# LayerNorm work exchanged between VectorE and GpSimd, and border copies moved to two hardware queues in four parts

### What is the reference?

```python
h = (x - x.mean(1)) / sqrt(x.var(1) + 1e-6)              # over the 96 channels
V, QK = conv1x1(h, Wv, bv), conv1x1(h, Wqk, bqk)
q, k, v = windows_of_8x8(roll(concat(QK, V), -4, -4))    # 3 heads of 32
attn = softmax(q * SCALE @ k.T + bias + MASK)
out = roll(windows_back(attn @ v), 4, 4)
conv = depthwise_5x5(reflect_pad(V, 2), Wdw) + bdw
x = x + conv1x1(conv + out, Wp, bp)
t = (x - x.mean(1)) / sqrt(x.var(1) + 1e-5)              # over the 96 channels
x = x + q_acc(q_mul(relu(q_linear(t, W1, b1))) @ q_mul(W2).T + q_mul(b2))
```

### What was edited?

The border copies and the corner copies, the latter now in the same four chunks, are issued one half each by SP and by ACT, before ACT stores the first q and k; each chunk of `conv_halo` products waits for its own 14 copies alone. VectorE alone stores the convolution's groups. In the steps GpSimd takes the centring and scaling of the feed-forward input (`tc`, `h8`), and VectorE takes the normalisation of all units of x, one step later than GpSimd did; they are turned one step later than before, in the step after their normalisation (n-2), and `last_step` is one more where a band follows. VectorE measures both in one pass, after the row maximum in place of before the scores, and GpSimd raises both to the power -1/2 in one instruction of up to 8 columns.

```diff
-            return STEPS if nxt is None else max(STEPS, units_of(nxt) + 2)
+            return STEPS if nxt is None else max(STEPS, units_of(nxt) + 3)
...
+        def halo_copies(w):
+
+            own, other, side = 64 * w, 64 * (1 - w), 1 if w else -1
+            yield own, own + LAST_ROWS, -NB
+            yield own + 16, own + FIRST_ROWS, NB
+            yield own + 32, other + OUTER, side
+
+        def copy_borders(eng, w):
+
+            for k in range(2):
+                eng.wait_ge(s_st[k], 16 * UN // 2)
+            for c0 in range(0, C, CHUNK):
+                a, n = SLOTS * c0 + NB, SLOTS * CHUNK - NB
+                for to, of, shift in halo_copies(w):
+                    eng.dma_start(view(area, a, 16, (1, n), at=to), view(v_own, PAD + a + shift, 16, (1, n), at=of)
+                                  ).then_inc(s_halo[c0 // CHUNK], 16)
+                for to, of, shift in corner_copies(w):
+                    eng.dma_start(view(area, a, 4, (1, n), at=to), view(v_own, PAD + a + shift, 4, (1, n), at=of)
+                                  ).then_inc(s_halo[c0 // CHUNK], 16)
+
+        def corner_copies(w):
+
+            own, other, side = 64 * w, 64 * (1 - w), 1 if w else -1
+            yield own + 48, other + LAST_ROWS, side - NB
+            yield own + 52, other + OUTER, side + NB
+            yield own + 56, other + LAST_ROWS + 12, -NB
+            yield own + 60, other + FIRST_ROWS + 8, NB
...
                 sp.wait_ge(s_ve, units_of(wrap))
...
+                copy_borders(sp, 0)
...
                 def from_halo(g):
                     c0, n = groups[g]
-                    if g == 0:
-                        pe.wait_ge(s_corners, 1)
                     for chunk in range(C // CHUNK):
                         if c0 <= CHUNK * chunk <= c0 + n:
-                            pe.wait_ge(s_halo[chunk], 16 * 6)
+                            pe.wait_ge(s_halo[chunk], 16 * 14)
...
+                    if in_range(n - 2, nxt):
+
+                        pe.wait_ge(s_xn, n - 1)
                         free(6)
-                        turn(u, 6, nxt)
-                        reader[6] = s_xh, u + 1
+                        turn(n - 2, 6, nxt)
+                        reader[6] = s_xh, n - 1
...
             def body(band, wrap, nxt):
+                act.wait_ge(s_ve, units_of(wrap))
+                copy_borders(act, 1)
+
                 act.wait_ge(s_qk0, 1)
                 copy(q_s, ps[0:C, qk_bank(0), :], SCALE)
...
-                    if c1 is not None:
-                        dve.wait_ge(s_t, c1 + 1)
-                        statistics(t_ring[c1 % T_RING], 3 + c1 % 2, s_tlink, 2 * c1, EPS_TOK, s_tst)
                     if n < UN:
...
                         v.reduce_max(rowmax, p_s.rearrange("p a h j m -> p (a h j) m"), AX_X).then_inc(s_mx, 1)
+                    sources = []
+                    if c1 is not None:
+                        dve.wait_ge(s_t, c1 + 1)
+                        if c1 >= 3:
+                            dve.wait_ge(s_h8, c1 - 2)
+                        sources.append((0, t_ring[c1 % T_RING], 4))
+                    if in_range(n, nxt):
+                        dve.wait_ge(s_xin[n % XIN_RING], 16 * (n // XIN_RING + 1))
+                        if n >= 3:
+                            dve.wait_ge(s_xn, n - 2)
+                        sources.append((4, xin[n % XIN_RING], unit_of(n, nxt)[2]))
+                    if sources:
+                        measure(n % 3, sources, s_link, 2 * measured(n, nxt) - 2, s_stat)
...
-                    if c1 is not None:
-
-                        v.tensor_tensor(tc, t_ring[c1 % T_RING], meanvar[:, 3 + c1 % 2, :, 0:1].broadcast_to([128, 4, C]),
-                                        ALU.subtract).then_inc(s_tc, 1)
...
-                        v.tensor_tensor(h8[c1 % 2], tc, small[:, 3 + c1 % 2, 2, :].unsqueeze(2).broadcast_to([128, 4, C]),
-                                        ALU.mult, saturate=False).then_inc(s_h8, 1)
...
-                    if in_range(n, nxt):
-                        unit(n, n > BY_POOL, nxt, True)
...
+                    if in_range(n - 1, nxt):
+                        u = n - 1
+                        dve.wait_ge(s_rl, measured(u, nxt))
+                        if u >= XN_RING:
+                            dve.wait_ge(s_back, u + 1 - XN_RING)
+                        for t in range(unit_of(u, nxt)[2]):
+                            last = normalise(u, t)
+                        last.then_inc(s_xn, 1)
...
+                    unit = unit_of(n, nxt)[2] if in_range(n, nxt) else 0
+                    if c1 is not None or unit:
+                        rstd(n % 3, 4 if c1 is None else 0, 4 + unit, measured(n, nxt))
                     if back is not None:
                         pool.wait_ge(s_oe, back + 1)
                         gp.tensor_tensor(o_s, o_s, conv_tile(back), ALU.add).then_inc(s_oa, 1)
...
+                    if c1 is not None:
+                        if c1 >= 1:
+                            pool.wait_ge(s_h8, c1)
+                        gp.tensor_tensor(tc, t_ring[c1 % T_RING], meanvar[:, n % 3, 0:4, 0:1].broadcast_to([128, 4, C]),
+                                         ALU.subtract).then_inc(s_tc, 1)
+                        pool.wait_ge(s_tc, c1 + 1)
+                        pool.wait_ge(s_rl, measured(n, nxt))
+                        if c1 >= 2:
+                            pool.wait_ge(s_hp, c1 - 1)
+                        gp.tensor_tensor(h8[c1 % 2], tc, small[:, n % 3, 2, 0:4].unsqueeze(2).broadcast_to([128, 4, C]),
+                                         ALU.mult, saturate=False).then_inc(s_h8, 1)
```

More of the change, by code:

```diff
@@ L77, in build @@
         table = sb("table", [128, 4, HEADS, 64])
[L78 to L81, removed]
+        stats = sb("stats", [128, 3, 8, 6])
+        meanvar = sb("meanvar", [128, 3, 8, 2])
+        small = sb("small", [128, 3, 3, 8])
+        power, eps = sb("power", [128, 8]), sb("eps", [128, 8])
         def view(t, offset, parts, *dims, at=0):
@@ L164, in build @@
         s_link, s_rl, s_nm = sem("s_statistics_link"), sem("s_x_rstd"), sem("s_x_minus_mean_rstd")
-        s_xsub, s_xnp = sem("s_x_minus_mean"), sem("s_x_normal_pool")
         s_xh, s_wrapped = sem("s_xh"), sem("s_wrapped")
         s_v, s_ve = sem("s_v"), sem("s_v_stored")
-        s_corners, s_halo = sem("s_corners"), [sem(f"s_halo{k}") for k in range(C // CHUNK)]
+        s_halo = [sem(f"s_halo{k}") for k in range(C // CHUNK)]
         s_qk0, s_qk0_e = sem("s_first_qk"), sem("s_first_qk_stored")
-        s_cv = [sem("s_conv_even"), sem("s_conv_odd")]
-        s_ce = [sem("s_conv_stored_act"), sem("s_conv_stored_dve")]
+        s_cv, s_ce = sem("s_conv"), sem("s_conv_stored")
         s_mix = sem("s_edges_mixed")
@@ L180, in build @@
         s_xres = [sem(f"s_xres{k}") for k in range(2)]
-        s_pr, s_t, s_tst, s_tr, s_h8, s_hp, s_ht = (sem(f"s_{n}") for n in (
-            "projected", "t", "t_statistics", "t_rstd", "h8", "h_turned", "h_stored"))
-        s_tlink, s_tc = sem("s_t_statistics_link"), sem("s_t_centred")
+        s_pr, s_t, s_h8, s_hp, s_ht = (sem(f"s_{n}") for n in (
+            "projected", "t", "h8", "h_turned", "h_stored"))
+        s_tc = sem("s_t_centred")
         s_f1, s_y = sem("s_ffn1"), sem("s_y16")
@@ L295, in load_x @@
                 if u >= XIN_RING:
[L296 to L302, removed]
+                    sp.wait_ge(s_xn, u + 1 - XIN_RING)
+                    if not beside:
+                        sp.wait_ge(s_xna, u + 1 - XIN_RING)
                 sp.dma_start(flat(xin[u % XIN_RING]), xr[band * UNITS + u]).then_inc(s_xin[u % XIN_RING], 16)
@@ L337, in body @@
                 for n in range(last_step(nxt)):
-                    if n >= 1 and in_range(n + XIN_RING - 1, nxt):
-                        load_x(band + 1, n + XIN_RING - 1, True)
+                    if n >= 2 and in_range(n + XIN_RING - 2, nxt):
+                        load_x(band + 1, n + XIN_RING - 2, True)
                     load, store = chunks(n + 1)[0], chunks(n)[4]
@@ L471, in from_halo @@
                                       stop=(k == n - 1))
-                    last.then_inc(s_cv[g % 2], 1)
+                    last.then_inc(s_cv, 1)
                 pe.wait_ge(s_mats, 16 * 8)
@@ L481, in body @@
                 pe.wait_ge(s_qk0_e, 1)
-                for e in range(2):
-                    pe.wait_ge(s_ce[e], (len(groups) + 1 - e) // 2)
+                pe.wait_ge(s_ce, len(groups))
                 scores()
@@ L684, in body @@
                 store_k(qk_bank(0) + 1).then_inc(s_qk0_e, 1)
[L686 to L691, removed]
                 meet(act, "act")
@@ L765, in link, with measure @@
                 dve.wait_ge(s_setup_link, links[0])
-            def statistics(src, k, link_sem, base, eps, done, between=(None, None), n=4):
-                for t in range(n):
-                    last = v.bn_stats(stats[:, k, t, :], src[:, t, :])
```

(60 more changed lines are left out.)

84 lines of the change are left out of this document (22 added, 62 removed).

### Where does the old version spend its time?

One profiled execution on the slowest core, in us unless ns is written; L12 is line 12 of the kernel. 1 busy time (PEld: TensorE's weight loads), 2 busy tenths in 40 slices (PEclk: granted clock), 3 DMA queues, 4 the chain that ended last, 5 costly groups with the idle time before them and its releaser, 6 DMA issues. The chain is left out here.

```text
span 1214.4 us, 34644 instructions; the slowest of 8 cores (1203.9 to 1214.4 us)
## 1 busy us (share of the span) xinstructions
PE 853.5 (70%) x13965; PEld 665.0 (55%) x13965; DVE 707.5 (58%) x2412; ACT 646.2 (53%) x1291; POOL 545.8 (45%) x505
## 2 busy tenths in 40 slices
PE   0693489898846089888755368898875627788885
PEld 0663467676634077666643266566653426566663
DVE  0470048889862037888873005889885300389887
ACT  0182048777633037878644006978764400378874
POOL 3141037777743017767752104768773210145543
PEclk9998689889865599989875678989985567799986
DMA  9434511111112721112110641111111163011111
GB/s 288 117 91 70 97 44 52 54 41 61 60 33 49 118 50 54 48 41 61 60 46 27 97 70 54 42 54 61 47 55 53 33 100 67 15 28 42 41 41 53
DMA packets 39012, 76.36 MB, mean 63 GB/s; under 512 B 7168, under 2 KB 36040, under 8 KB 36672
## 3 DMA queue, kind: packets, MB, share of 16 engines
q1 hardware_dynamic: 36673, 59.65, 20.5%
q10 hardware_dynamic: 1152, 9.44, 2.4%
q0 software_dynamic: 1024, 5.01, 2.0%
HBM read 41.55 MB, written 12.58 MB: 45 GB/s over the span
## 5 line engine op out<-in xcount | busy, mean ns | idle before, releaser
L618 ACT ACTIVATE area<-ps 128x384 f32<-128x384 f32 (+4 forms) x449 | 227.4, 548 | 157.3 <-PE ps L589 63.0
L963 POOL TENSOR_TENSOR small<-small,power 128x4 f32<-128x4 f32 x157 | 189.1, 1204 | 196.9 <-DVE small L779 196.3
L618 ACT ACTIVATE kept<-ps 64x256 f32<-64x256 f32 (+3 forms) x384 | 187.8, 489 | 73.2 <-PE ps L573 30.6
L618 ACT ACTIVATE v_own<-ps 128x384 f32<-128x384 f32 (+5 forms) x152 | 81.2, 548 | 235.0 <-PE ps L469 217.8
L869 DVE COPY v_own<-ps 128x476 f32<-128x476 f32 (+2 forms) x29 | 18.8, 649 | 262.6 <-PE ps L469 262.6
L469 PE MATMUL ps<-area,conv_halo 64*64 64x68 f32 (+1 forms) x1536 | 62.3, 235 | 121.4 <-POOLq L996 121.4
L534 PE MATMUL ps<-area,w_s 96*128 96x512 f16 x192 | 82.5, 462 | 59.9 <-DVE area L901 57.2
L469 PEld LDWEIGHTS ps<-area,conv_halo 64*64 64x64 f32 x1536 | 55.7, 142 | 125.2 <-POOLq L996 122.0
L362 PE MATMUL ps<-ident_s,area 128*96 128x128 f32 x357 | 77.9, 358 | 61.5 <-DVE area L785 42.9
L1010 POOL TENSOR_TENSOR area<-area 128x768 f32<-128x768 f32 x64 | 94.9, 1483 | 51.4 <-DVE area L908 51.4
L370 PE MATMUL ps<-wv_s,win 97*64 97x96 f32 x1428 | 98.5, 292 | 25.7 <-ACT win L618 25.6
(11 more groups left out here) (73 smaller groups left out, 1730.4 us busy)
## 6 DMA issues: line engine op xcount, KB each, us to landing
kept<-in_xr SPq DMA_DIRECT2D x93, 192.0 KB, 2.4
area<-v_own SPq DMA_DIRECT2D x96, 151.9 KB, 6.3
area<-in_xw SPq DMA_DIRECT2D x64, 192.0 KB, 2.4
out<-area SPq DMA_DIRECT2D x64, 192.0 KB, 1.9
conv_own<-in_own ACTq DMA_DIRECT2D x4, 1536.0 KB, 17.1
area<-v_own POOLq DMA_DIRECT2D x32, 152.7 KB, 4.1
conv_halo<-in_halo ACTq DMA_DIRECT2D x4, 768.0 KB, 29.5
area<-in_pick SPq DMA_DIRECT2D x1, 480.0 KB
```

The source lines that it names most:

```text
L618: return nc.scalar.activation(o, i, ACT.Copy, scale=scale)
L963: return gp.tensor_tensor(small[:, k, 2, :], small[:, k, 1, :], power[:], ALU.pow)
```

### How fast was the old version?

| | |
|---|---|
| time, median of three runs | 1219.96 us |
| the profiled execution's own time, and its span | 1216.18 us, 1214.4 us |
| busy share of the span: PE, PEld | 70%, 55% |
| DVE, ACT, POOL | 58%, 53%, 45% |
| DMA share and rate from 385 to 423 us | 0.72, 108 GB/s |
| granted TensorE clock there, and from 455 to 600 us | 0.59, 0.92 |
| busy of 145 us from 455 to 600: PE, DVE, ACT, POOL | 126.70, 122.73, 113.54, 104.75 us |
| busy of 90 us from 600 to 690: PE, DVE, ACT, POOL | 50.31, 40.28, 32.11, 33.76 us |

### What was predicted before the run?

Three stretches, each bounded otherwise: convolution by awaited copies, steps after attention by the normalisation-turning-stores chain, attention steps by TensorE, 87% busy, waiting for scores. Gains of 64, 31 and 31 us, together 126, give 1094 us, range 1035 to 1165.

### Did it help?

Change in run time: -10.8%.

The changed kernel takes 1088.45 us (median of four runs, 1083.62 to 1095.88) where the kernel before takes 1219.53 us: a ratio of 0.892, 95% interval 0.886 to 0.898. 1094 us had been forecast.

The account below looks back on a forecast made before the run.

Parts of the forecast that it names:

- The convolution stage: Copies before halo products: the first chunk suffices and two queues carry the bytes, saving 16 us in each of four bands, 64 us.
- The steps after the attention: Steps following attention: normalisation comes a step ahead of the turning, gaining about 31 us.
- the 2 us a step and the 5 us: After attention: 2 us gained from each of some 6, 6 and 11 steps, one added 5 us step in three bands.
- The steps with attention: Attention steps: TensorE waits less for VectorE's scores, half a microsecond from each of 62 steps, 31 us.
- GpSimd had room: Attention steps: GpSimd was taken to have room; part of the 31 us term, with no size of its own.
- TensorE's wait would go: Attention steps: TensorE waits 13.5 us in 14 steps for scores; statistics before them move behind; part of the 31 us.
- VectorE would have less to do: Attention steps: VectorE loses two h8 instructions, one of 1.41 us, for four short ones; part of the 31 us.
- The strongest way to the other side: Four-engine corner copies lengthen convolution up to 20 us a band, GpSimd's work cancels step gains: about 1240 us; slower: 0.06.
- The 56 equal copies in place of about 32: Convolution copies, in the slower case: load on the busiest DMA engines if corner copies last as long as border copies.

### Why the kernel became faster, and where the prediction was right or wrong

The main cause is that the convolution no longer waits for the last of its copies. Before, its first halo product stood behind eight uncut corner copies on GpSimd's queue, 38.2 us after the first copy in the second band; now it needs only the 14 copies of its chunk, and products run while later chunks travel. The four stages fell from 268.8 to 210.5 us, 58 of 126 us, and as the median of the eight cores from 265.7 to 197.2 us. With the changed copies but a wait for all of them, the stages took 277.5 us and nothing was gained. With the copy part alone the kernel took 1152.7 us, with the rest alone 1151.4 us. The second cause is that a unit's normalisation and its turning no longer stand in one step; for the most part it makes the 48 us gained after the attention.

**The convolution stage: right in mechanism and near in size.** Forecast were 64 us, from the first chunk sufficing and from two queues that carry the bytes faster. Both are shown, the second only for cut corners. With all copies cut, ordered and on one queue the stages took 229.8 us, so the second queue is worth 19 of the 58 us on the slowest core and 33 of the 68 us on the median core. Two queues for the borders with the corners left whole on GpSimd's queue gave 296.8 us, worse than the 282.1 us of the copies as before (296.4 and 268.9 us on the median core). Forecast was that the DMA engines would be 90% busy and the copies end 36 us after they start. In the first band they were 92% busy and the last wait for a copy ended 27.9 us after the first copy, in the second 78% and 40.8 us: right as an average at best. Why the second band is slower, on every core of the changed kernel, stays open.

**The steps after the attention: the mechanism right, the size too small.** Forecast were 31 us, 2 us a step less the cost of 5 us for one step more in three bands; measured were 48.3 us. Normalising and turning a unit stood in one step, and TensorE's turning waited 42.9 us for VectorE's normalisation over the run; with a step between them it waits for it no more. The mis-sized terms are the 2 us a step and the 5 us: six steps of the second band fell from 53.3 to 35.9 us, 2.9 us a step, and what follows the last of them, with the step that was added, took 5.0 us where it had taken 5.8. Over the first three bands 15.3, 17.9 and 13.9 us were gained where 7, 7 and 17 had been forecast. With GpSimd normalising all units, copies and exchange as before, these stretches fell from 251.5 to 214.2 us, so 37 us come without the exchange. There the turning still waited 29.3 us over the run for GpSimd; how much of the other 11 us that is was not taken apart. Part of the gain may be the granted clock, which rose in the second band's stretch from 0.65 to 0.80 as the waits went; it was not separated.

**The steps with attention: wrong by half.** Forecast were 31 us, half a microsecond from 62 steps, on the ground that TensorE would wait less for the scores, that VectorE loses two instructions for four short ones and that GpSimd had room. Measured were 14.7 us. Two steps of this failed.

The first is that TensorE's wait would go: it moved. Over the run its wait for the scores fell from 57.2 to 17.2 us, but its wait for GpSimd's addition of the convolution rose from 9.3 to 46.0 us. GpSimd now has the merged power ahead of that addition: in a step at 462 us the addition had its input at 463.20 us and began at 464.16 us, when the power of eight columns, 1.65 us, was done.

The second is that VectorE would have less to do: over one band's attention its busy time rose from 126.3 to 132.6 us. The two instructions given up had taken 7.7 and 16.9 us there, and the short ones, four a step, took 26.5 us in all, at 561 ns each against a median of 324 ns over the run. Bias and relu went from 347 to 788 ns, without being changed, because GpSimd's two new instructions run beside them: in such a step three take 2.12 us, and 0.87 us where neither runs. With one of these, the centring of 0.83 us, left out of GpSimd, bias and relu fell to 554 ns and the attention stretches from 580.0 to 555.9 us; not all of these 24 us need be VectorE's, as GpSimd's own chain is shorter there too. GpSimd had given up two instructions of 0.83 us as well, but in that band those had not run beside bias and relu. It had room in its own time, but not beside VectorE's. How the lost half divides between the two steps was not measured. In the last band, where no unit is prepared beside, nothing was gained: its attention took 132.5 us before, and 136.8 us after on the slowest core, 131.6 us on two others.

**The strongest way to the other side: its premise supported, its price not.** It said that a corner copy of four partitions uses four DMA engines and takes as long as one of sixteen, that the stage grows for it by up to 20 us a band, and that GpSimd's new work takes back what the steps gain. At the end of the first band's copies the two queues kept 24.8% of sixteen engines busy, about four (the rows stand below), and in the second band SP spent 3.64 to 5.86 us on four corner copies and 2.71 to 6.29 us on three border copies. The 56 equal copies in place of about 32, and the 20 us a band, were the author's estimates, and no run shows them: the stage shrank by 9 to 19 us a band. The overlap of products and copies is not the only reason: with a wait for all copies the stage grew by 2 us a band on average. The steps with attention kept 14.7 of the 31 us forecast.

So the near agreement of the whole, 126 us forecast and 126.2 us between the two spans, is luck: it is made of a term that was 17 us too small, one that was 16 us too large and one, the convolution, 6 us too large on the slowest core, with 4.9 us ahead of the first copy that were not forecast. The other kernels began their copies at 97.5 to 98.8 us, between the 99.4 and 94.5 us of before and after, and the 4.9 us are not put down to the change.

A rival is that shorter waits raise TensorE's granted clock, and so the speed of the steps. For the waits of the convolution it does not hold: with the copies alone the attention stretches took 592.5 us against 594.7 us. For the waits within the steps it is open, as said.

### What carries over to other kernels?

When an engine waits for many transfers, ask first which of them its first product needs, cut them all along that order, the small ones too, and wait by piece; a second queue comes on top of that (here 19 to 33 us beside 36 to 39), and it gave nothing while uncut transfers on a third queue were still awaited (stages of 296.8 us against 282.1). Keep a producer and its consumer in different steps of a pipelined loop. When work is moved to an engine with idle time, look at what runs on its neighbour in the same moments, and at what now stands behind the new work in that engine's order: here VectorE gave work away and its busy time rose from 126.3 to 132.6 us, and TensorE's wait for GpSimd's addition rose from 9.3 to 46.0 us as its wait for VectorE's scores fell from 57.2 to 17.2 us.

### What did the runs show of the hardware?

**VectorE beside GpSimd.** Two stretches of the timeline after. In a step with attention, three bias-and-relu instructions take 2.12 us while GpSimd's centring and scaling run:

```profile
465.38 0.83 POOL L991 TENSOR_TENSOR area<-area,meanvar 128x384 f32<-128x384 f32 x1
465.41 2.12 DVE L931 TENSOR_SCALAR area<-area,cols 128x512 f16<-128x512 f16 x3
...
466.28 0.83 POOL L997 TENSOR_TENSOR kept<-area,small 128x384 fp8e5<-128x384 f32 x1
```

After the attention, beside GpSimd's power of four columns, the same three take 0.87 us:

```profile
582.25 1.19 POOL L950 TENSOR_TENSOR small<-small,power 128x4 f32<-128x4 f32 x1 [0.35 <-DVE small L768]
...
583.06 0.87 DVE L931 TENSOR_SCALAR area<-area,cols 128x512 f16<-128x512 f16 x3
```

In nine successive steps with attention the three take 2.11 to 2.12 us. With the centring left out, and so beside one GpSimd instruction of 0.83 us, they take 1.47 us in nine successive steps, and 0.87 us in a step where none runs beside them. Four normalisations of VectorE take 1.91 us beside GpSimd's addition of 1.26 us, and 1.05 us in the step at 582 us, beside the power. Beside bias and relu it is the power that takes longer: in thirteen successive steps of the kernel before they took 0.87 to 0.88 us, and the power of four columns 1.73 to 1.74 us, where it mostly took 1.02 us otherwise.

Why VectorE takes longer beside the centring and the scaling (2.12 against 0.87 us), and GpSimd beside bias and relu (1.74 against 1.02 us), was not shown.

**Copies of four partitions.** The DMA share in 40 slices of 1.2 us and the packets from 94 to 142 us, the first band's convolution after:

```profile
DMA  0969994679996199899899985222332200000000
...
DMA packets 1031, 5.09 MB, mean 106 GB/s; under 512 B 512, under 2 KB 512, under 8 KB 512
```

There are 24 border copies of 16 partitions, 151.9 KB each, and 32 corner copies of four, 38.0 KB each, so 9.5 KB a partition in both. The 512 small packets are 24 x 16 + 32 x 4, one for each partition of a copy, and tell nothing of the engines. The busy share does: 0.89 from the first copy to 124 us, but from 124.7 to 132 us, with all copies issued by 123 us and corner copies last, the two queues take these shares of sixteen engines:

```profile
q1 hardware_dynamic: 75, 0.38, 12.5%
q10 hardware_dynamic: 75, 0.37, 12.3%
```

Together that is 24.8%, about four of sixteen. On each of the eight cores the copies of this band end in three to seven such slices of 2 or 3 tenths. That it is the corner copies which kept four engines busy is concluded from the order of issue; which engine took which copy was not shown.

**GpSimd's queue beside the others.** Eight corner copies of 153 KB each, issued within 4.2 us, were awaited until 38 us after the first border copy beside one queue of borders (second band, before), and until 46.9 us after it beside two (second band, corners uncut). In the latter case the 24 border copies had all been issued 15 us before.
